# Reordering low parts, shared experts and filler matmuls in a scan-and-experts kernel

### What is the reference?

```python
# layer 1: scan of h over 256 steps, 4 heads, state 64 x 64
h = a * h + bt * (Bprev x xprev) + g * (B_t x x_t);  y = C_t . h
x = layernorm(x + rmsnorm(y * silu(z)) * norm_weight @ W_out)
# layer 2: one shared expert and 2 of 8 routed experts for each row
h_shared = gelu(x @ shared_w1 + shared_b1) @ shared_w2 + shared_b2
sel_w, sel_idx = top_k(softmax(x @ router_w + router_b), 2)   # weights normalised
residual = sum over e of combine[:, e] * (gelu(x @ exp_w1[e] + exp_b1[e]) @ exp_w2[e] + exp_b2[e])
out = layernorm(x + h_shared + residual)
```

### Which lines change?

- GpSimd's subtraction for the low part of a sequence (`low_part`) moves from the end of step k+1 to step k+2 ahead of `rotate`; the last but two sequence's goes behind `ln_rows` of the next. The addition that numbered the second copy of the rows is replaced by a table `second_id` that ScalarE copies (three copies in place of two).
- The low part of the second bias moves from VectorE to GpSimd, as two operations in the setup.
- VectorE: from step 2 on the weight split stands ahead of the choice, and the diagonal ahead of the row shift. ScalarE: two sine and cosine tables stand earlier in step 0, and a weight split goes to step 1.
- TensorE: 12 filler matmuls in place of 4 in the first step, 9 new ones in step 0, and the 6 of each step also in step 1.
- Six shared units stand ahead of the routed ones and two behind; the second product of unit 3 stands ahead of the wait for routed rows, those of units 4 and 5 ahead of the first products of units 6 and 7. In these six units ScalarE casts `gh`. The softmax weights of the chosen experts are computed on VectorE behind unit 5 in place of unit 0.

```diff
-NS0 = 4
+NS0 = 6
-EARLY = 1
+EARLY = 6
...
+            gp.tensor_scalar(b2a[32:33, :, :], b2a[32:33, :, :], WS, None, ALU.mult).then_inc(s_b2w, 1)
+            pool.wait_ge(s_b2w, 1)
+            gp.tensor_tensor(b2p[32:33, :, :], b2a[32:33, :, :], b2h[32:33, :, :], ALU.subtract).then_inc(s_b2w, 1)
...
-                pool.wait_ge(s_rows, 2 * b + 2)
-                r1 = rows[:, b % 4, 1, :, P:RW]
-                gp.tensor_tensor(r1, r1, ones[:, 0:2 * (RW - P)].rearrange("p (j f) -> p j f", j=2),
-                                 ALU.add).then_inc(s_row1, 1)
-                pool.wait_ge(s_row1, b + 1)
+                pool.wait_ge(s_rows, 3 * b + 3)
...
                     distances(k + 2)
                     spots(k + 2)
+                if live(k, -2):
+                    low_part(k - 2)
+                if live(k, 2):
                     if k < 0:
                         pool.wait_ge(s_Em, EM)
                     rotate(k + 2)
...
-                if live(k, -1):
-                    low_part(k - 1)
...
             ln_rows(NSEQ - 2)
+            low_part(NSEQ - 3)
             rms_rows(NSEQ - 1)
...
+                    if n < NS0 and f % 2 == 1:
+                        w = slice((f - 1) * TS, (f + 1) * TS)
+                        if f == 1 and n > 1:
+                            act.wait_ge(s_O, n - 1)
+                        act.wait_ge(s_g, 4 * n + f + 1)
+                        ac.copy(gh[:, par, w], g[:, par, w]).then_inc(s_gh, 1)
...
             def unit(n, par):                       # ScalarE; VectorE alike with low()
+                if n == NS0 - 3:
+                    gelu(n + 2, par)
                 if has(n + 3) and routed(n + 3):
                     x_high(n + 3, 1 - par)
-                if has(n + 2):
+                if n != NS0 - 3 and has(n + 2):
                     gelu(n + 2, par)
...
+                if k > 1:
+                    split_low(k + 1)
                 if live(k, -2):
                     choose_first(k - 2)
                     choose_second(k - 2)
...
-                if live(k, 0) and k > 0:
+                if k == 1:
                     split_low(k + 1)
                 if live(k, -2):
                     positions(k - 2)
+                if k > 1:
+                    diagonal(k + 1)
                 if live(k, -1):
                     shift_rows(k - 1)
-                if live(k, 1):
+                if k < 2:
                     diagonal(k + 1)
...
-                    keep_warm(1, 4)
+                    keep_warm(1, 12)
...
-                if live(k, -2):
+                if live(k, -1):
                     pe.wait_ge(s_x1p, 2 * k)
-                    if k == 2:
-                        pe.wait_ge(s_cst, 17)
                     hold_clock(7, 6)
...
+                if k == 0:
+                    pe.wait_ge(s_cst, 17)
+                    hold_clock(1, 9)
...
             def unit(n, par):                       # TensorE
+                if NS0 - 3 < n < NS0:
+                    second(n, par, NE)
                 if has(n + 2):
                     first(n + 2, par, experts.get(n + 2, NE))
+                if n == NS0 - 3:
+                    second(n, par, NE)
                 if has(n + 3) and routed(n + 3):
                     turn_rows(n + 3, 1 - par)
                 read_expert(n + 3)
-                second(n, par, experts.get(n, NE))
+                if n < NS0 - 3 or n >= NS0:
+                    second(n, par, experts.get(n, NE))
```

More of the change, by code:

```diff
@@ L79, in build @@
         half = sb("half", [P, 4])
+        second_id = sb("second_id", [P, NT, RW - P])
         epsr = sb("epsr", [P, 2])
@@ L280, in build @@
         s_b2 = sem("s_b2")
+        s_b2w = sem("s_b2w")
         s_one = sem("s_one")
@@ L284, in build @@
         s_rows = sem("s_rows")
-        s_row1 = sem("s_row1")
+        s_sid = sem("s_sid")
         s_sel = sem("s_sel")
@@ L448, in _ @@
                     allow_small_or_imprecise_dtypes=True).then_inc(s_cst, 1)
+            gp.iota(second_id[:, :, :], pattern=[[2 * P, NT], [0, RW - P]], base=1, channel_multiplier=2,
+                    allow_small_or_imprecise_dtypes=True).then_inc(s_sid, 1)
             gp.memset(one16[:, :], 0.0).then_inc(s_one, 1)
@@ L468, in _ @@
                                  base=32 * q, pattern=[[1, 32]], channel_multiplier=-1).then_inc(s_eye, 1)
+            pool.wait_ge(s_eye, 5)
+            pool.wait_ge(s_b2, 1)
+            gp.tensor_scalar(b2a[32:33, :, :], b2a[32:33, :, :], WS, None, ALU.mult).then_inc(s_b2w, 1)
+            pool.wait_ge(s_b2w, 1)
+            gp.tensor_tensor(b2p[32:33, :, :], b2a[32:33, :, :], b2h[32:33, :, :], ALU.subtract).then_inc(s_b2w, 1)
+            pool.wait_ge(s_b2w, 2)
             pool.wait_ge(s_dt, 1)
@@ L601, in _ @@
             act.wait_ge(s_one, 2)
-            ac.mul(b2p[0:1, :, :], b2a[0:1, :, :], WS).then_inc(s_b2, 1)
+            ac.mul(b2h[32:33, :, :], b2a[32:33, :, :], WS).then_inc(s_b2, 1)
             act.wait_ge(s_dtb, 1)
@@ L615, in _ @@
             ac.activation(spare[:, :], expA[:, 0:1], ACT.Sin, scale=0.0).then_inc(s_A, 1)
-            ac.mul(b2h[32:33, :, :], b2a[32:33, :, :], WS).then_inc(s_b2, 1)
+            ac.mul(b2p[0:1, :, :], b2a[0:1, :, :], WS).then_inc(s_b2, 1)
             act.wait_ge(s_Aneg, 2)
@@ L684, in lay_rows @@
                     act.wait_ge(s_cst, 16)
+                    act.wait_ge(s_sid, 1)
                 if b > 3:
                     act.wait_ge(s_xg[b % 4], 64 * (b // 4))
-                for c in range(2):
-                    ac.copy(rows[:, b % 4, c, :, :], hid[:, 2 * b:2 * b + 2, :]).then_inc(s_rows, 1)
+                ac.copy(rows[:, b % 4, 0, :, :], hid[:, 2 * b:2 * b + 2, :]).then_inc(s_rows, 1)
+                ac.copy(rows[:, b % 4, 1, :, 0:P], hid[:, 2 * b:2 * b + 2, 0:P]).then_inc(s_rows, 1)
+                ac.copy(rows[:, b % 4, 1, :, P:RW], second_id[:, 2 * b:2 * b + 2, :]).then_inc(s_rows, 1)
             def split_high(e):
@@ L704, in step @@
                     keep_x(k + 1)
+                if k == 1:
+                    split_high(2)
                 if live(k, 2):
@@ L710, in step @@
                     split_high(0)
-                split_high(k + 2)
+                if k == 0:
+                    angles(2)
+                    angles(3)
+                else:
+                    split_high(k + 2)
                 if live(k, 0):
@@ L717, in step @@
                     lay_rows(k - 1)
-                if k == 0:
-                    angles(2)
-                    angles(3)
             def x_high(n, par):
@@ L984, in diagonal @@
                     v.tensor_tensor(e, e, spot[r, b % 2, :, :, :], ALU.add).then_inc(s_Em, 1)
[L986 to L989, removed]
             def step(k):
@@ L1032, in low @@
                         dve.wait_ge(s_O, n - 1)
-                    dve.wait_ge(s_g, 4 * n + 2 * q + 2)
-                    v.tensor_copy(gh[:, par, w], g[:, par, w]).then_inc(s_gh, 1)
+                    if n >= NS0:
+                        dve.wait_ge(s_g, 4 * n + 2 * q + 2)
+                        v.tensor_copy(gh[:, par, w], g[:, par, w]).then_inc(s_gh, 1)
                     dve.wait_ge(s_gh, 2 * n + q + 1)
@@ L1045, in unit @@
             def unit(n, par):
+                if n == NS0 - 3:
+                    low(n + 2, par)
                 if has(n + 3) and routed(n + 3):
                     x_low(n + 3, 1 - par)
-                if has(n + 2):
+                if n != NS0 - 3 and has(n + 2):
                     low(n + 2, par)
@@ L1057, in _ @@
             table(3)
-            bias_low()
             steps(step)
@@ L1478, in _ @@
             pe.wait_ge(s_wl, 2 * NE + 2)
-            pe.wait_ge(s_b2, 3)
+            pe.wait_ge(s_b2, 2)
+            pe.wait_ge(s_b2w, 2)
             pe.wait_ge(s_P, NSEQ)
@@ L1514, in _ @@
             pe.wait_ge(s_dg, 2 * NT)
[L1515 to L1519, removed]
+            for c in range(NCH - 2):
                 add_routed(c)
+                if c > 2 and c < 5:
+                    carry(c + 3)
+            add_routed(NCH - 2)
+            add_routed(NCH - 1)
 def live(k, off):
```

### What does the profiler show before the change?

How to read it: one execution, slowest core, us unless ns; L and a number is a source line. 1 busy time by engine, 2 the same in 40 slices (tenths; PEclk the granted TensorE clock), 3 DMA queues, 4 the chain that set the end, 5 groups by cost and what they waited for, 6 DMA issues and landing times.

```text
span 277.7 us, 6981 instructions
## 1 busy us (share of the span) xinstructions
PE 238.7 (86%) x2209; PEld 191.3 (69%) x2209; DVE 211.5 (76%) x553; ACT 172.4 (62%) x439; POOL 159.7 (57%) x213
## 2 busy tenths in 40 slices
PE   8998696879997787879988739999999999999970
PEld 3876355557665665646645638888888888899970
DVE  1149989586999999999777998777778777778470
ACT  2578286964564747466253924677888888874071
POOL 8266457252679788785757710166665655674180
PEclk9999979895999999989999959999999999999996
DMA  7746999842120403030101111122222223101831
GB/s 221 277 180 208 270 409 382 339 154 78 49 68 0 116 2 106 10 107 10 43 11 49 51 49 42 41 81 67 70 72 67 71 79 83 56 14 32 270 97 57
DMA packets 22165, 30.46 MB, mean 110 GB/s; under 512 B 3088, under 2 KB 17111, under 8 KB 22132
## 3 DMA queue, kind: packets, MB, share of 16 engines
q1 hardware_dynamic: 18928, 25.04, 27.5%
q0 software_dynamic: 2496, 4.27, 4.7%
q10 hardware_dynamic: 708, 0.72, 0.8%
HBM read 15.88 MB, written 15.04 MB: 111 GB/s over the span
## 4 chain that ended last, share of the span: by engine, by line
PE 36%; POOL 9%; issue 4%; DVE 4%; DMA 2%; ACT 1%; SPq 0%; POOLq 0%; ACTq 0%; DVEq 0%
PE ps L1436 7%; PE ps L1435 5%; POOL routed_rows L531 5%; PE ps L1437 5%; PE ps L1379 4%; PE ps L1381 4%; PE ps L1380 4%; PE ps L1396 2%; PE ps L1430 2%; PE ps L1494 1%; POOL frs L583 1%; DMA routed_rows<-rows,posu 1%; DMA cum<-routed_rows 1%; POOL rstd L513 1%; PE ps L1501 0%
## 5 line engine op out<-in xcount | busy, mean ns | idle before, releaser
L557 POOL DMA_INDIRECT routed_results<-cum,idall x46 | 48.1, 1045 | 44.7 <-ACT cum L752 36.7
L1436 PE MATMUL ps<-w2p,U 128*128 (+1 forms) x248 | 49.2, 224 | 0.1
L1435 PE MATMUL ps<-w2p,V 128*128 (+1 forms) x248 | 49.0, 224 | 0.0
L1437 PE MATMUL ps<-w2p,U 128*128 (+1 forms) x248 | 48.6, 222 | 0.0
L1036 DVE TENSOR_TENSOR V<-dt,U 128x512 f16<-128x512 f32 x62 | 42.9, 692 | 2.1
L1034 DVE CAST U<-dt 128x512 f16<-128x512 f32 x62 | 28.6, 461 | 19.1 <-PE ps L1437 15.3
L531 POOL DMA_INDIRECT routed_rows<-rows,posu x32 | 31.9, 998 | 9.7 <-issue 7.3
L744 ACT ACTIVATE dt<-ps,bcur 128x256 f32<-128x256 f32 x92 | 36.1, 483 | 0.0
L1436 PEld LDWEIGHTS ps<-w2p,U 128*128 128x128 f16 x248 | 24.5, 99 | 3.0 <-issue 0.5
L1435 PEld LDWEIGHTS ps<-w2p,V 128*128 128x128 f16 x248 | 24.5, 99 | 1.4
L1379 PE MATMUL ps<-xh,sc 128*128 128x256 f16 x92 | 25.1, 273 | 0.2 <-ACT dt L744 0.2
(11 more groups left out here) (232 smaller groups left out, 657.4 us busy)
## 6 DMA issues: line engine op xcount, KB each, us to landing
routed_rows<-filler SPq DMA_DIRECT2D x13, 660.0 KB, 8.2
cum<-routed_rows SPq DMA_DIRECT2D x23, 132.0 KB
w1r<-in_w SPq DMA_DIRECT2D x9, 256.0 KB, 2.7
w2r<-in_w SPq DMA_DIRECT2D x9, 256.0 KB, 3.1
cum<-cum_rows SPq DMA_DIRECT2D x4, 512.0 KB, 7.9
dt<-cum_rows SPq DMA_DIRECT2D x4, 512.0 KB, 4.9
hid<-in_hidden SPq DMA_DIRECT2D x4, 256.0 KB, 5.5
cosT<-routed_results SPq DMA_DIRECT2D x4, 256.0 KB, 3.8
```

Source lines behind the costliest of these rows:

```text
L557: gp.indirect_dma_start(out=yk, out_offset=bass.IndirectOffsetOnAxis(ap=idall[:, r, s:s + 1], axis=0), in_=yr[:, r % 4, s, :], in_offset=None,
L1435: te.matmul(to, gl[:, par, c0:c0 + P], w2e[:, f, 0, :], start=False, stop=False)
L1436: te.matmul(to, gh[:, par, c0:c0 + P], w2e[:, f, 1, :], start=False, stop=False)
L1437: m = te.matmul(to, gh[:, par, c0:c0 + P], w2e[:, f, 0, :], start=False, stop=(f == FC - 1))
```

### What were the times without the change?

| what | value |
|---|---|
| the profiled execution's own time / its span | 279.46 us / 277.7 us |
| busy: TensorE, VectorE, ScalarE, GpSimd | 238.7, 211.5, 172.4, 159.7 us |
| VectorE busy from 70 to 90 us | 18.56 of 20 us |
| weighing instructions (line 874) of two steps start at | 106.46 and 121.11 us |
| granted TensorE clock, 30 to 50 and 50 to 70 us | 0.86 and 0.80 |
| a ScalarE cast of 128 x 512 to fp16 (line 696), a table load | 0.62 us, 1.28 us |
| scatters of routed rows end; first load of them starts; TensorE's first transpose | 159.4, 161.8, 163.93 us |
| last scatter of results is issued; their reload starts, us to landing | 252.53; 254.79, 3.8 us |

### What was predicted before the run?

The prediction saw three stages with different limits, VectorE bounding the recurrent steps and ScalarE pacing the turn to the experts. Gains of 6 + 0.7 + 0.5 + 1.3 + 0.5 = 9 us, taken as 8.2, gave 274.0 us, range 269.5 to 279.0.

### What happened to the run time?

New time over old: 1.0186, so slower.

The changed kernel takes 286.69 us (median of four runs, 284.51 to 287.48) beside 282.31 us for the kernel before: the ratio is 1.0186, with a 95% interval of 1.0122 to 1.0251. It is slower. The profiled execution took 286.38 us (span 284.5 us); that of the kernel before, 279.46 us, lies 2.9 us under its median, so the two traces are compared by stretches.

The account below looks back on a forecast made before the run.

Parts of the forecast that it names:

- the 8.5 us forecast for it: Recurrent scan: 6 us over four steps, 0.7 us for the bias, 0.5 us for the clock, 1.3 us in the last step.
- filling TensorE's 5.89 us wait for the routed rows: Turn to the experts: two more shared units fill TensorE's wait for the first routed rows; 0.5 us counted as gain.
- ScalarE was the pace: Six shared units: ScalarE, now also casting, takes about 19 us with two table loads and paces, not the rows.
- The end: Behind the last scatter: two units fewer stand there, and results return some 6 us after its issue; no separate term.
- The forecast's own sentence on a slower outcome: Steps paced by a new wait, routed units delayed by casts, last scatter bare for 3 us: about 284 us; chance 0.05.
- Scan, 1.5 us in each of four steps: Recurrent steps: moving low part and weight split shortens VectorE's slow operations, 0.68 + 0.8 us a step, 6 us in sum.
- The first steps, 0.7 us for the bias and 0.5 us for the clock: Scan's start: bias product off VectorE gains 0.7 us net; added fillers in the first two steps may spare 0.5 us.
- The last step, 1.3 us off GpSimd's path: Last scan step: a low part and an addition leave GpSimd's path, gaining 1.3 us.

### Why was the prediction wrong?

The forecast was 274.0 us, faster; the kernel took 286.69 us, slower by 1.86%. A step is the scan's work on one sequence, a unit the work of one expert on 256 rows.

**The main cause of the slowdown is the expert part.** With six shared units ahead, ScalarE's casts, the later softmax weights and the new orders put alone into the kernel before, it took 1.0171 (1.0101 to 1.0240) of its time; with the scan's changes alone it took 0.9899 (0.9843 to 0.9955). The stretch from the first expert product to the first addition of routed results grew from 109.70 to 115.03 us. Why the scan gave 2 to 3 us and not the 8.5 us forecast for it is told further down.

**The step that failed there: filling TensorE's 5.89 us wait for the routed rows was counted as a net gain of 0.5 us, with the waits behind the first routed product and at the end of the loop not priced in the sum.** Up to the first routed product the forecast held. It started 22.72 us after the first expert product in place of 16.26 us, and TensorE had by then done two first and three second products more, an estimate of 7.0 us from 1.32 and 1.45 us for one in the traces: half a microsecond ahead. ScalarE was the pace, as forecast, with 20.2 us for the six units and two table loads (153.12 to 173.27 us) against 19 us, and 4.6 us of waits for ScalarE and VectorE stood in place of the 5.89 us. The loss came behind that point. TensorE waited 1.32 and 1.07 us for the low parts of routed rows, where the kernel before had one wait of 0.19 us, and 2.31 us for the reload of the results, where that had none; some 1.3 us more are spread thin.

The 1.07 us are the nine small operations for the softmax weights, which before ran beside the wait and now stood ahead of a routed unit's low part. Put back they left 1.0085 of the time before and took 1.6 us off the stretch. The 1.32 us belong to the new order, by the trace: the second products of two shared units were moved ahead of first products, so TensorE had none left to run while the rows that it turned at 179.35 us went through ScalarE and VectorE until 180.81 us. That order was not tried alone. With the casts back on VectorE the first routed product started 20.6 us after the first expert product in place of 22.7 us, and the kernel took 1.0070 of the time before: the casts cost some 2 us, but the stretch stayed 2.6 us longer than before, as the later waits (1.30, 1.03 and 2.13 us) remained.

**The end was named, but no number for it stood in the sum.** The forecast said that two units fewer stand behind the last scatter and that its results return some 6 us after its issue; they came 5.3 us after it (262.00 to 267.29 us). TensorE had work for all but 2.31 us of that. The forecast's own sentence on a slower outcome, with a chance of 0.05, named 3 us there. With four units behind the routed ones, in the kernel before and in the one with the scan's changes alone, TensorE did not wait there.

**Scan, 1.5 us in each of four steps: the operations got shorter as forecast, the steps by 0.6 us at most.** The two slow operations of the choice fell from 0.40 and 0.62 us to 0.17 us each, the weight split from 1.50 to 0.68 us; three steps took 14.11, 15.78 and 14.10 us, beside 14.84, 14.64 and 14.65 us. The split had filled the time in which TensorE did the scores and then the ranking; without it, VectorE waited for the ranking products, 1.07 us in the steps with TensorE's clock at 1.00 and 2.31 us in those in which it fell (0.69 from 92 to 97 us). VectorE had been the pace, and TensorE's clock then hardly showed: with the scan of before, the step up to the last weighing took 11.53 us with a clock of 0.66 from 122 to 127 us and 11.58 us in another trace with 1.00 there. Now it shows in the step. With only the ranking moved ahead of the scores a step took 13.46 us and the kernel 0.9971 of the time before: most of the forecast gain was there, 1.2 us a step, behind a wait in a list of TensorE that the forecast had not followed. The Trainium skill, "SBUF — State Buffer", section "Who interferes with whom", says that a VectorE instruction with two SBUF inputs contends with a GpSimd instruction that reads SBUF, and one with at most one SBUF input, outside its two-port modes, does not. The trace agrees: the slow operations read two SBUF tiles, and the second of the products ahead of the rotation, with one operand in PSUM, took 1.21 us from 111.89 us although GpSimd's low part began at 112.68 us, like the first, which ended ahead of that low part (1.22 us).

**The first steps, 0.7 us for the bias and 0.5 us for the clock: of the right sign, and not sure in every execution.** The first weighing came 1.39 us earlier and the third 2.70 us, with the granted clock at 1.00 from 32 to 57 us, where it had been 0.72 from 32 to 37 and 0.66 from 47 to 52 us. In five of the six traces with these fillers the third weighing starts at 57.8 to 58.9 us, beside 60.48 and 62.70 us in the two without them; in the sixth the clock was 0.50 from 47 to 52 us all the same, and it starts at 63.36 us.

**The last step, 1.3 us off GpSimd's path: it lost 3.9 us.** From the last weighing to the first expert product it took 22.44 us in place of 18.53 us. The row shift (a small operation of VectorE for the layer norm) now came 2.30 us after the positions (0.70 us before), as the diagonal stood between, and from the shift to the last gating, VectorE's product of the scan's last output, it took 8.15 us in place of 6.00 us, with TensorE at half clock: eight products that take 1.14 us took 2.06 us. The two can be told apart. With the shift ahead of the diagonal again the distance was 20.90 us, still at half clock, so the order cost 1.5 us. In an execution with the same scan and only the casts moved, the clock was full in that stretch and the distance 20.27 us, so the clock cost 2.2 us, and not in every execution. What brings it down stays open. The low part itself did leave the path, and won nothing that these waits did not take back.

### What carries over to other kernels?

Work that fills a wait on one engine has to pass through the others as well: add up what each extra unit asks of every engine before counting the wait as won, follow the loop beyond the filled wait, and see which transfer loses its cover at its other end. When an operation is moved out of a place, look for what it hid there: an instruction list of another engine may end later, and reordering that list may be the cheaper half of the change. A wait in the shadow is a good place for small odd work; moving it to a place where the pipeline is full shows its whole length. And before a mean over steps is compared, look at the single steps and at the clock in each: 14.66 us was here two steps of 14.1 us and one of 15.8 us.

### What did the runs show of the hardware that was not expected?

TensorE's granted clock fell from 1.00 to 0.50 (from 2.4 to 1.2 GHz) in the last scan step of the changed kernel, from about 129.3 to 136 us, while filler products ran; from 127.13 us on TensorE had been busy without a gap, after an idle stretch of 0.71 us. Its wait of 1.20 us for ScalarE's rows began at 129.67 us, after the fall, and removing that wait did not keep the clock up. The fall does not come in every execution of the same scan: with only the casts moved the clock was 0.66 from 122 to 127 us and 1.00 from 132 to 137 us.

GpSimd's two scatters of a unit's results (1.12 and 0.97 us, with pauses of 0.30 and 0.36 us) come every 2.77 us (257.81 to 260.58 us), the same as a shared unit on TensorE (2.76 us from one first product to the next, 253.64 to 256.40 us), so scatters that come late do not catch up behind shared units.
